# The last layer norm of a transformer layer moves from a VectorE pass into the store's PSUM evictions on ScalarE

## The chip, the cores and the metric

The kernel runs as one program on the 8 cores of one Trainium2 chip (trn2). Each core works on its own 2048 of the 16,384 tokens, with no exchange between cores. The metric is the device time in microseconds of the slowest core.

## The reference

One layer in fp32, input x of 2 x 8192 tokens x 1024 features:

```python
def _L0_attn_ref(x, ...):
    h = rmsnorm(x, attn_norm_w)
    x = x + linear_attention(h, Wq, Wk, Wv, Wo, attn_out_norm_w)   # 8 heads of 128, chunks of 128
    h = rmsnorm(x, mlp_norm_w)
    return x + jax.nn.silu(h @ Wgate) * (h @ Wup) @ Wdown
def _L0_ffn_ref(x, U1, V1, b1, U2, V2, b2):
    H = jax.nn.gelu((x @ U1) @ V1 + b1)
    return (H @ U2) @ V2 + b2

x = _layernorm(x + _L0_attn_ref(x, ...), axis=-1)
x = _layernorm(x + _L0_ffn_ref(x, ...), axis=-1)
```

The `_layernorm` has no weights: (x - mean) / sqrt(var + 1e-5). The change concerns the second one.

## The kernel before

Ahead of the tokens of its own, a core reads the tokens that precede them in the sequence (12 groups of 512), accumulates the state of the linear attention from them, and splits the large weights into a high and a low bf16 part. From then on it works on four tiles (`tl`, `NT` = 4) of 512 tokens (`TT`). Nearly all matmuls are three bf16 products that together stand for one fp32 product.

Within a tile the data lie feature-major: 128 features on the partitions, 512 tokens along the free dimension, eight such blocks (`KC`) for 1024 features. `x0` and `x1` are two such buffers; `A` is a large work buffer, whose four quarters are tracked as `A0` to `A3`; `ps0` to `ps7` are the PSUM banks. The order of the work in a tile is: transposes of K into `stage`, the attention in four chunks of 128 tokens, the output projection into `x1`, gate and up and down of the MLP, a layer norm into `A`, load and transpose of the next tile's input (`emit_intr_xg`), the low-rank feed-forward, whose sum is written to `x1`, and then the end of the tile:

```python
stats_ln(sb["x1"], X1K)
if tl + 1 < NT:
    stats_rms(sb["x0"], X0K, 4, 5, "rrep2")
    emit_qkv()
apply_ln(sb["x1"], X1K,
         lambda kc: sb["x1"][:, kc * TT:(kc + 1) * TT],
         X1K)
emit_store(tl)
```

`stats_ln` sums x and its squares over the eight blocks and then over the partitions (a matmul with a column of ones), works out the mean and the inverse deviation of each token as rows of 512 (`rowb` is 1/deviation, `rowc` is mean times that), and spreads both rows over 128 partitions: two matmuls with a row of ones into `ps2` and `ps3`, and two VectorE copies to `rrep` and `mrep`. `stats_rms` does the like for the next tile's first norm, and `emit_qkv` its three projections. `apply_ln` then makes a multiplication by `rrep` and a subtraction of `mrep` for each of the eight blocks, in place in `x1`. `emit_store` transposes `x1` back to token-major, four 128x128 blocks into one bank, evicts each bank with a VectorE copy to `A`'s last quarter, and after two banks has POOL issue the transfer of 128 tokens to `y`.

Every engine works through its own list in order. A helper (`Em.op`) puts a wait ahead of an instruction for each named resource that it reads or writes and that another instruction, on whatever engine or its own, still has to write or to read. The store's evictions all write the one resource `A3`, and the transfers to `y` read it. `v_op` records a VectorE operation (all show line 196 in the profile), `s_act` a ScalarE one (line 201), `mm` matmuls (line 182), `trs` transposes (line 190) and `dma` transfers (line 175).

Of the kernel before, what the change touches and what calls it, by code (L numbers as in the profile page):

```python
# [5 lines left out]
F32 = mybir.dt.float32  # L6
BF16 = mybir.dt.bfloat16
AF = mybir.ActivationFunctionType
ALU = mybir.AluOpType
# [6 lines left out]
TT = 512  # L16
NT = 4
TCORE = TT * NT
CPT = TT // 128
# [68 lines left out]
def build_nc():  # L88
# [29 lines left out]
    with ExitStack() as ctx:  # L118
        e = ctx.enter_context
        sb = {}  # L120
        for name, shape, dt in [
            ("A", [128, 16384], F32),
            ("x0", [128, 4096], F32), ("x1", [128, 4096], F32),
            ("hhb", [128, 8192], BF16),
            ("stage", [128, 4096], F32),
            ("wa", [128, 8192], BF16), ("wb", [128, 8192], BF16),
            ("sg", [128, 1024], F32),
            ("Ssb", [128, 1024], F32),
            ("att", [128, 1024], F32), ("on_", [128, 1024], F32),
            ("Pb", [128, 2048], BF16),  # L130
            ("sp0", [128, 512], F32), ("sp1", [128, 512], F32),
            ("ro", [128, 8], F32), ("ro2", [128, 8], F32),
            ("mask", [128, 128], F32), ("ident", [128, 128], F32),
            ("ta0", [128, 512], F32), ("ta1", [128, 512], F32),
            ("tb", [128, 512], F32), ("tc", [128, 512], F32),
            ("rrep", [128, 512], F32), ("mrep", [128, 512], F32),
            ("rrep2", [128, 512], F32),
            ("onesc", [128, 1], F32), ("onesr", [1, 128], F32),
            ("negc", [128, 1], F32), ("cu1c", [128, 2], F32),
            ("ceps", [128, 1], F32), ("cD", [128, 1], F32),  # L140
            ("cDV", [128, 1], F32), ("cNH", [128, 1], F32),
            ("g1c", [128, 8], F32), ("g2c", [128, 8], F32),
            ("b1c", [128, 32], F32), ("b2c", [128, 8], F32),
            ("gocol", [128, 1], F32),
            ("rq", [128, 4], F32), ("rcol", [128, 4], F32),
            ("Hb", [128, 3072], BF16),
        ]:
            sb[name] = e(nc.sbuf_tensor(name, shape, dt))
# [4 lines left out]
        def ap(g, off, dims):  # L153
            return bass.AP(_h(g), off, dims)

        def aap(off, dims):
            return bass.AP(_h(A), off, dims)
# [20 lines left out]
        def mm(items, reads=(), writes=()):  # L178
            def fn(ee, items=tuple(items)):
                last = None  # L180
                for (o, l, r, s, p) in items:
                    last = ee.matmul(o, l, r, start=s, stop=p)  # L182
                return last
            return E.op("T", fn, reads=reads, writes=writes)
# [9 lines left out]
        def v_op(name, *args, reads=(), writes=()):  # L194
            def fn(ee, name=name, args=args):
                return getattr(ee, name)(*args)  # L196
            return E.op("V", fn, reads=reads, writes=writes)

        def s_act(out, in_, func, bias=0.0, scale=1.0, reads=(), writes=()):
            def fn(ee):  # L200
                return ee.activation(out, in_, func, bias=bias, scale=scale)  # L201
            return E.op("S", fn, reads=reads, writes=writes)
# [11 lines left out]
        for nm_, (off_, n_, t_) in rawv.items():  # L214
# [18 lines left out]
             writes=["A0", "A1"])  # L233
# [96 lines left out]
            v_op("tensor_copy", sb[dst][:, :], ps[bcbank][:, :],  # L330
                 writes=[dst, f"ps{bcbank}"])

        def stats_ln(src, srcres):
            if isinstance(srcres, str):
                srcres = [srcres]
            for kc in range(KC):
                if kc == 0:
                    v_op("tensor_copy", sb["tc"][:, :], src[:, 0:TT],
                         reads=[srcres[kc % len(srcres)]], writes=["tc"])
                else:  # L340
                    v_op("tensor_add", sb["tc"][:, :], sb["tc"][:, :],
                         src[:, kc * TT:(kc + 1) * TT],
                         reads=[srcres[kc % len(srcres)]], writes=["tc"])
            for kc in range(KC):
                tsl = "ta0" if kc % 2 == 0 else "ta1"
                s_act(sb[tsl][:, :], src[:, kc * TT:(kc + 1) * TT], AF.Square,
                      reads=[srcres[kc % len(srcres)]], writes=[tsl])
                if kc == 0:
                    v_op("tensor_copy", sb["tb"][:, :], sb[tsl][:, :],
                         reads=[tsl], writes=["tb"])  # L350
                else:
                    v_op("tensor_add", sb["tb"][:, :], sb["tb"][:, :], sb[tsl][:, :],
                         reads=[tsl], writes=["tb"])
            mm([(ps[0][0:1, :], sb["onesc"][:, :], sb["tc"][:, :], True, True)],
               reads=["onesc", "tc"], writes=["ps0"])
            mm([(ps[1][0:1, :], sb["onesc"][:, :], sb["tb"][:, :], True, True)],
               reads=["onesc", "tb"], writes=["ps1"])
            s_act(rowa, ps[0][0:1, :], AF.Copy, scale=sb["cD"][0:1, 0:1],
                  reads=["cD"], writes=["mrep", "ps0"])
            s_act(rowb, ps[1][0:1, :], AF.Copy, scale=sb["cD"][0:1, 0:1],  # L360
                  reads=["cD"], writes=["rrep", "ps1"])
            v_op("tensor_mul", rowc, rowa, rowa, reads=["mrep"], writes=["tb"])
            v_op("tensor_sub", rowb, rowb, rowc, reads=["tb"], writes=["rrep"])
            s_act(rowb, rowb, AF.Ln, bias=sb["ceps"][0:1, 0:1],
                  reads=["ceps"], writes=["rrep"])
            s_act(rowb, rowb, AF.Exp, scale=sb["cNH"][0:1, 0:1],
                  reads=["cNH"], writes=["rrep"])
            v_op("tensor_mul", rowc, rowa, rowb,
                 reads=["mrep", "rrep"], writes=["tb"])
            mm([(ps[2][:, :], sb["onesr"][:, :], rowb, True, True)],  # L370
               reads=["onesr", "rrep"], writes=["ps2"])
            mm([(ps[3][:, :], sb["onesr"][:, :], rowc, True, True)],
               reads=["onesr", "tb"], writes=["ps3"])
            v_op("tensor_copy", sb["rrep"][:, :], ps[2][:, :], writes=["rrep", "ps2"])
            v_op("tensor_copy", sb["mrep"][:, :], ps[3][:, :], writes=["mrep", "ps3"])
# [15 lines left out]
        items = []  # L391
# [222 lines left out]
        def emit_store(tl):  # L614
            for c in range(CPT):
                for kcg in range(2):
                    bank = (c * 2 + kcg) % 4
                    items = []
                    for j in range(4):
                        kc = kcg * 4 + j  # L620
                        items.append((ps[bank][:, j * 128:(j + 1) * 128],
                                      ap(sb["x1"], kc * TT + c * 128, [[4096, 128], [1, 128]]),
                                      sb["ident"][:, :]))
                    trs(items, reads=X1K + ["ident"], writes=[f"ps{bank}"])
                    v_op("tensor_copy",
                         aap(12288 + c * 1024 + kcg * 512, [[16384, 128], [1, 512]]),
                         ps[bank][:, :], writes=["A3", f"ps{bank}"])
                dma("G", ap(y_t, (tl * TT + c * 128) * D, [[D, 128], [1, D]]),
                    aap(12288 + c * 1024, [[16384, 128], [1, 1024]]),
                    reads=["A3"])  # L630
# [6 lines left out]
        for tl in range(NT):  # L637
            for c in range(CPT):
                for hg in range(2):
                    bank = (c * 2 + hg) % 4  # L640
                    items = []
                    for j in range(4):
                        h = hg * 4 + j
                        items.append((ps[bank][:, j * 128:(j + 1) * 128],
                                      aap(K_OFF + h * TT + c * 128, [[16384, 128], [1, 128]]),
                                      sb["ident"][:, :]))
                    trs(items, reads=["A1", "ident"], writes=[f"ps{bank}"])
                    v_op("tensor_copy",
                         ap(sb["stage"], c * 1024 + hg * 512, [[4096, 128], [1, 512]]),
                         ps[bank][:, :], writes=[f"st{c}", f"ps{bank}"])  # L650

            for i in range(CPT):
                for bg in range(2):
# [339 lines left out]
                     ALU.add, ALU.add,  # L993
                     reads=["b2c", "A0"], writes=[f"x1k{oc2}", f"ps{bank}"])

            stats_ln(sb["x1"], X1K)
            if tl + 1 < NT:
                stats_rms(sb["x0"], X0K, 4, 5, "rrep2")
                emit_qkv()
            apply_ln(sb["x1"], X1K,  # L1000
                     lambda kc: sb["x1"][:, kc * TT:(kc + 1) * TT],
                     X1K)
            emit_store(tl)

        for s, v in sorted(E.cnt.items()):
# [56 lines left out]
```

How the kernel before makes its waits and increments, by code:

```python
            def run(ee):  # L1015
                for item in E.ops[key]:
                    if item[0] == "w":
                        ee.wait_ge(sems[item[1]], item[2])
                    else:
                        _, fn, sem, inc = item
                        fn(ee).then_inc(sems[sem], inc)
```

## Time and profile before

| | us |
|---|---|
| timed runs, two | 5293.15 and 5722.48 |
| their median | 5507.82 |
| the profiled execution | 5094.24 |
| its span on the slowest core | 5092.6 |
| spans of the eight cores | 5074.7 to 5092.6 |
| TensorE matmul busy (share of the span) | 4057.7 (80%) |
| VectorE busy | 1517.4 (30%) |
| ScalarE busy | 826.1 (16%) |
| POOL busy | 295.3 (6%) |

The rows of the profile name the engines PE (TensorE matmul), PEld (TensorE weight load), DVE (VectorE), ACT (ScalarE), POOL (GpSimd) and SP. A row `out<-in` names the buffers without their numbers, so `x` is `x0` or `x1`, and `ps` any bank. A busy share is an average over stages with different limits. An fp32 matmul shows as two records. The granted clock is a share of TensorE's 2.4 GHz.

### The profile page before, as it was taken

To read this page: it belongs to the slowest core of one execution; us is meant where nothing else is said; L and a number is where in the kernel's file an instruction comes from. 1 tells how busy PE (TensorE), PEld (TensorE's weight loads), DVE (VectorE), ACT (ScalarE), POOL (GpSimd) and SP (SyncE) were. 2 spreads that over 40 slices of the span, in tenths; PEclk is the share of its full clock that TensorE was granted. 3 is DMA by queue.
4 is the path that set the end of the run, shared out by engine and by line. 5 is a ranking of instruction groups with operands and counts; after the bars stand their busy time and mean duration, and the time that the engine had idled before them with its cause. 6 is when DMAs were issued, how large, how long until landed. Compare 5 with 4: busy or idle time off the path is not lost.

```text
span 5092.6 us, 49168 instructions; the slowest of 8 cores (5074.7 to 5092.6 us)
## 1 busy us (share of the span) xinstructions
PE 4057.7 (80%) x18698; PEld 1984.0 (39%) x18698; DVE 1517.4 (30%) x2164; ACT 826.1 (16%) x1085; POOL 295.3 (6%) x65
## 2 busy tenths in 40 slices
PE   4444543979799997877999888689997795999986
PEld 1221221764444443344444333434443344444432
DVE  4343443322322114233221232322213314322033
ACT  2222222100211003101110031111101401111022
POOL 1323323100000000000000000000000000000000
PEclk7776776989899998888999998889998897999997
DMA  4544545321233442213335422033353221333621
GB/s 154 205 186 181 215 183 205 116 83 56 85 104 104 85 95 69 66 42 91 100 106 93 91 66 76 29 104 99 100 99 75 75 72 45 83 99 91 108 75 42
DMA packets 688425, 515.98 MB, mean 101 GB/s; under 512 B 272905, under 2 KB 654913, under 8 KB 674370
## 3 DMA queue, kind: packets, MB, share of 16 engines
q1 hardware_dynamic: 675522, 428.94, 30.9%
q10 hardware_dynamic: 10368, 75.50, 3.6%
q0 software_dynamic: 2304, 8.39, 0.4%
q8 instruction: 153, 2.51, 0.2%
q14 instruction: 78, 0.64, 0.0%
HBM read 428.90 MB, written 83.89 MB: 101 GB/s over the span
## 4 chain that ended last, share of the span: by engine, by line
PE 70%; DVE 10%; DMA 6%; ACT 5%; POOL 5%; issue 3%; DVEq 0%; ACTq 0%; SPq 0%; POOLq 0%
PE ps L182 69%; POOL wb L206 5%; DVE on_ L196 2%; ACT wb L201 1%; DVE A L196 1%; DVE tb L196 1%; DVE ta L196 1%; DVE hhb L196 1%; ACT hhb L201 1%; DVE rq L196 1%; PE ps L190 1%; ACT x L201 1%; DMA l_wd<-wb 1%; DMA y<-A 1%; DMA l_wg<-wb 1%
## 5 line engine op out<-in xcount | busy, mean ns | idle before, releaser
L182 PE MATMUL ps<-hhb,wa 128*128 128x512 bf16 x3840 | 867.4, 384 | 0.0
L182 PE MATMUL ps<-hhb,wb 128*128 128x512 bf16 x3840 | 851.0, 379 | 0.0
L182 PE MATMUL ps<-hhb 128*128 128x512 bf16 x1728 | 427.9, 414 | 481.0 <-DVE hhb L196 419.6
L182 PEld LDWEIGHTS ps<-hhb,wa 128*128 128x128 bf16 x3840 | 379.2, 99 | 463.5 <-issue 21.7
L182 PEld LDWEIGHTS ps<-hhb,wb 128*128 128x128 bf16 x3840 | 375.7, 98 | 453.1
L182 PE MATMUL ps<-A,wb 128*128 128x512 bf16 (+2 forms) x2112 | 483.3, 390 | 10.4 <-DVE A L196 10.4
L182 PE MATMUL ps<-A,wa 128*128 128x512 bf16 (+1 forms) x1984 | 442.6, 386 | 32.7 <-DVE A L196 20.1
L182 PEld LDWEIGHTS ps<-hhb 128*128 128x128 bf16 x1728 | 179.4, 105 | 729.2 <-issue 560.6
L182 PEld LDWEIGHTS ps<-A,wb 128*128 128x128 bf16 (+1 forms) x2112 | 219.9, 107 | 269.2 <-issue 42.7
L182 PEld LDWEIGHTS ps<-A,wa 128*128 128x128 bf16 (+1 forms) x1984 | 198.8, 103 | 274.2 <-issue 59.0
L196 DVE TENSOR_TENSOR ta<-ps,rrep 128x512 f32<-128x512 f32 x128 | 88.5, 691 | 574.5 <-PE ps L182 574.5
L175 POOL DMA_DIRECT2D y<-A x16 | 8.7, 542 | 4133.6 <-DVE A L196 4133.6
L196 DVE TENSOR_TENSOR A<-A,ps 128x512 f32<-128x512 f32 x288 | 197.9, 687 | 160.8 <-PE ps L182 153.9
L182 PE MATMUL ps<-Pb,wa 128*128 128x512 bf16 x768 | 193.3, 390 | 51.8 <-ACT sp L201 44.7
L201 ACT ACTIVATE ta<-x 128x512 f32<-128x512 f32 x128 | 79.5, 628 | 835.8 <-DVE x L196 717.2
L201 ACT ACTIVATE A<-sp 128x512 bf16<-128x512 f32 x160 | 100.7, 630 | 693.3 <-DVE sp L196 686.7
L196 DVE TENSOR_TENSOR ta<-ps,x 128x512 f32<-128x512 f32 x32 | 22.1, 692 | 631.1 <-PE ps L182 631.1
L182 PE MATMUL ps<-Hb,wb 128*128 128x512 bf16 x768 | 188.8, 382 | 6.9 <-DVE Hb L196 5.8
L196 DVE TENSOR_TENSOR sp<-ps,rrep 128x512 f32<-128x512 f32 x136 | 94.0, 691 | 288.4 <-PE ps L182 288.4
L206 POOL TENSOR_TENSOR wb<-wa,wb 128x4096 bf16<-128x4096 f32 x18 | 142.9, 7938 | 344.5 <-ACT wb L201 266.3
L196 DVE TENSOR_TENSOR A<-sp,A 128x512 bf16<-128x512 f32 x160 | 110.7, 692 | 172.3 <-ACT A L201 172.3
L206 POOL TENSOR_TENSOR wb<-x,wb 128x4096 bf16<-128x4096 f32 x18 | 142.9, 7937 | 314.2 <-ACT wb L201 237.9
(128 smaller groups left out, 3064.6 us busy)
## 6 DMA issues: line engine op xcount, KB each, us to landing
stage<-xin SPq DMA_DIRECT2D x64, 512.0 KB, 4.6
wa<-h_wg SPq DMA_DIRECT2D x64, 512.0 KB, 4.1
wa<-l_wg SPq DMA_DIRECT2D x64, 512.0 KB, 5.3
wb<-h_wu SPq DMA_DIRECT2D x64, 512.0 KB, 4.1
wb<-l_wu SPq DMA_DIRECT2D x64, 512.0 KB, 5.4
wa<-h_wd SPq DMA_DIRECT2D x16, 1024.0 KB, 6.8
wa<-l_wd SPq DMA_DIRECT2D x16, 1024.0 KB, 11.0
wb<-h_wd SPq DMA_DIRECT2D x16, 1024.0 KB, 7.0
```

The source lines that it names most:

```text
L175: return E.op(eng, lambda ee, d=dst, s=src: ee.dma_start(d, s), reads=reads, writes=writes, dma=True)
L182: last = ee.matmul(o, l, r, start=s, stop=p)
L190: last = ee.transpose(o, i, idn)
L196: return getattr(ee, name)(*args)
L201: return ee.activation(out, in_, func, bias=bias, scale=scale)
L206: return getattr(ee, name)(*args)
```

## The change

Three things are changed.

- `stats_ln` gets a parameter `bcast`. For the second layer norm it is off: the two rows are not spread over the partitions. Instead each is turned into four columns of 128 tokens (`rcol2` and, negated, `mcol`), by four matmuls of 128x1 into `ps6` and four into `ps7` and two VectorE operations of 128x4.
- The second layer norm's `apply_ln` goes. In `emit_store` the eviction of the transposed bank becomes a ScalarE activation, Identity, with `rcol2` as scale and `mcol` as bias, one value for each partition, that is, for each token.
- The evictions of the transposed K at the beginning of a tile become ScalarE copies.

```diff
+            ("rcol2", [128, 4], F32), ("mcol", [128, 4], F32),
...
-        def stats_ln(src, srcres):
+        def stats_ln(src, srcres, bcast=True):
...
+            if not bcast:
+                items = []
+                for c in range(CPT):
+                    items.append((ps[6][:, c:c + 1],
+                                  ap(sb["rrep"], c * 128, [[512, 1], [1, 128]]),
+                                  sb["onesr"][0:1, 0:1], True, True))
+                mm(items, reads=["onesr", "rrep"], writes=["ps6"])
...
+                mm(items, reads=["onesr", "tb"], writes=["ps7"])
+                v_op("tensor_copy", sb["rcol2"][:, :], ps[6][:, 0:CPT],
+                     writes=["rcol2", "ps6"])
+                v_op("tensor_scalar", sb["mcol"][:, :], ps[7][:, 0:CPT],
+                     sb["negc"][:, 0:1], None, ALU.mult,
+                     reads=["negc"], writes=["mcol", "ps7"])
+                return
...
                     trs(items, reads=X1K + ["ident"], writes=[f"ps{bank}"])
-                    v_op("tensor_copy",
-                         aap(12288 + c * 1024 + kcg * 512, [[16384, 128], [1, 512]]),
-                         ps[bank][:, :], writes=["A3", f"ps{bank}"])
+                    s_act(aap(12288 + c * 1024 + kcg * 512, [[16384, 128], [1, 512]]),
+                          ps[bank][:, :], AF.Identity,
+                          scale=sb["rcol2"][:, c:c + 1], bias=sb["mcol"][:, c:c + 1],
+                          reads=["rcol2", "mcol"], writes=["A3", f"ps{bank}"])
...
                     trs(items, reads=["A1", "ident"], writes=[f"ps{bank}"])
-                    v_op("tensor_copy",
-                         ap(sb["stage"], c * 1024 + hg * 512, [[4096, 128], [1, 512]]),
-                         ps[bank][:, :], writes=[f"st{c}", f"ps{bank}"])
+                    s_act(ap(sb["stage"], c * 1024 + hg * 512, [[4096, 128], [1, 512]]),
+                          ps[bank][:, :], AF.Copy, writes=[f"st{c}", f"ps{bank}"])
...
-            stats_ln(sb["x1"], X1K)
+            stats_ln(sb["x1"], X1K, bcast=False)
             if tl + 1 < NT:
                 stats_rms(sb["x0"], X0K, 4, 5, "rrep2")
                 emit_qkv()
-            apply_ln(sb["x1"], X1K,
-                     lambda kc: sb["x1"][:, kc * TT:(kc + 1) * TT],
-                     X1K)
             emit_store(tl)
```

## Rows read from the trace of the kernel before

**Rows 1.** The page: the span, and the chain that ended last by engine.

```profile
span 5092.6 us, 49168 instructions; the slowest of 8 cores (5074.7 to 5092.6 us)
...
PE 70%; DVE 10%; DMA 6%; ACT 5%; POOL 5%; issue 3%; DVEq 0%; ACTq 0%; SPq 0%; POOLq 0%
PE ps L182 69%; POOL wb L206 5%; DVE on_ L196 2%; ACT wb L201 1%; DVE A L196 1%; DVE tb L196 1%; DVE ta L196 1%; DVE hhb L196 1%; ACT hhb L201 1%; DVE rq L196 1%; PE ps L190 1%; ACT x L201 1%; DMA l_wd<-wb 1%; DMA y<-A 1%; DMA l_wg<-wb 1%
```

**Rows 2.** Timeline, tile 0's end: start, duration, instruction, [idle before and its releaser].

```profile
2214.33 0.75 DVE L196 TENSOR_SCALAR A<-ps,rcol 128x512 f32<-128x512 f32 x1 [4.43 <-PE ps L182]
2214.99 0.68 DVE L196 TENSOR_TENSOR ta<-x,rrep 128x512 f32<-128x512 f32 x1
...
2226.93 0.69 DVE L196 TENSOR_TENSOR x<-ta,mrep 128x512 f32<-128x512 f32 x1
...
2227.76 5.00 PE L190 MATMUL ps<-ident,x 128*128 128x128 f32 x24 [13.54 <-DVE x L196]
2228.95 0.69 DVE L196 COPY A<-ps 128x512 f32<-128x512 f32 x1 [1.34 <-PE ps L190]
...
2231.15 0.70 POOL L175 DMA_DIRECT2D y<-A  x1 [1284.89 <-DVE A L196]
2234.39 0.69 DVE L196 COPY A<-ps 128x512 f32<-128x512 f32 x1 [3.88 <-DMA y<-A]
```

**Rows 3.** Timeline of the K transposes: tile 0's (three rows), then tile 1's.

```profile
1238.95 0.60 PE L190 MATMUL ps<-ident,A 128*128 128x128 f32 x4
...
1239.89 0.68 DVE L196 COPY stage<-ps 128x512 f32<-128x512 f32 x1
...
1240.12 2.81 PE L190 MATMUL ps<-ident,A 128*128 128x128 f32 x24 [0.57 <-DVE A L196]
...
2246.24 0.68 DVE L196 COPY stage<-ps 128x512 f32<-128x512 f32 x1
...
2251.45 2.02 PE L182 MATMUL ps<-A 128*128 128x128 f32 x16 [1.21 <-DVE stage L196]
```

**Rows 4.** Timeline of the statistics at tile 0's end, before the projections.

```profile
2069.32 2.04 PE L182 MATMUL ps<-rrep,onesr 1*128 1x512 f32 x2 [4.69 <-ACT rrep L201]
...
2073.78 0.42 DVE L196 COPY tb<-ta 128x512 f32<-128x512 f32 x1
...
2085.59 1.70 PE L182 MATMUL ps<-onesr,rrep 1*128 1x1 f32 x8
...
2087.39 0.16 DVE L196 COPY rcol<-ps 128x4 f32<-128x4 f32 x1 [7.48 <-PE ps L182]
```

**Rows 5.** Timeline: the store's first transposes of tiles 1 and 2; the last tile's end.

```profile
3228.84 4.53 PE L190 MATMUL ps<-ident,x 128*128 128x128 f32 x24 [13.54 <-DVE x L196]
...
4232.16 4.62 PE L190 MATMUL ps<-ident,x 128*128 128x128 f32 x24 [13.54 <-DVE x L196]
...
5051.91 2.04 PE L182 MATMUL ps<-rrep,onesr 1*128 1x512 f32 x2 [4.69 <-ACT rrep L201]
...
5069.14 4.28 PE L190 MATMUL ps<-ident,x 128*128 128x128 f32 x24 [13.48 <-DVE x L196]
5070.33 0.69 DVE L196 COPY A<-ps 128x512 f32<-128x512 f32 x1 [1.34 <-PE ps L190]
```

**Rows 6.** ScalarE's groups: count, busy us, mean ns, idle before and its releasers.

```profile
L201 ACT ACT_TABLE_LOAD x17 | 21.8, 1283 | 74.8 <-DVE sp L196 48.5 <-DMA stage<-xin 14.6 <-DVE rrep L196 7.7
L201 ACT ACTIVATE sp<-ps,gocol 128x512 f32<-128x512 f32 x32 | 21.7, 679 | 47.0 <-PE ps L190 47.0
...
L201 ACT ACTIVATE ta<-ps 128x512 f32<-128x512 f32 x32 | 19.1, 598 | 730.8 <-PE ps L182 730.8
...
L201 ACT ACTIVATE tc<-ps,ceps,cD 1x512 f32<-1x512 f32 x8 | 6.2, 770 | 24.0 <-PE ps L182 24.0
```

**Rows 7.** Windows: stretch, length, PE, PEld, DVE, ACT, POOL busy, granted clock, DMA share.

```profile
1246.00:1306.00 60.00, 38.59 (x276) 37.27 (x274) 23.53 (x36) 14.43 (x26) 0.00 (x0) 0.83 0.10 27
...
2252.00:2312.00 60.00, 39.75 (x278) 38.27 (x276) 23.51 (x36) 14.43 (x26) 0.00 (x0) 0.83 0.10 28
...
1373.00:1711.00 338.00, 337.93 (x1546) 153.36 (x1546) 87.29 (x127) 40.96 (x64) 0.00 (x0) 0.99 0.35 93
```

More of the change, by code:

```diff
@@ L369, in stats_ln @@
                  reads=["mrep", "rrep"], writes=["tb"])
+            if not bcast:
[5 more added lines that the diff above has]
+                mm(items, reads=["onesr", "rrep"], writes=["ps6"])
+                items = []
+                for c in range(CPT):
+                    items.append((ps[7][:, c:c + 1],
+                                  ap(sb["tb"], c * 128, [[512, 1], [1, 128]]),
+                                  sb["onesr"][0:1, 0:1], True, True))
+                mm(items, reads=["onesr", "tb"], writes=["ps7"])
[5 more added lines that the diff above has]
+                return
             mm([(ps[2][:, :], sb["onesr"][:, :], rowb, True, True)],
```

## The prediction

> **What bounds the kernel now.** The span is 5092.6 us and the profiled execution took 5094.24 us, so 1.6 us lie around it. The chain that ended last shows what sets it: TensorE carries 70% of the chain, VectorE 10%, DMA 6%, ScalarE 5% [rows 1]. The kernel is a string of dense TensorE stretches with seams between them, and the edits touch only seams. So I went next to the timeline, to the seam at the end of each tile, where the layer norm is applied and the tile is stored.
>
> There the reader sees TensorE wait. After the last V-projection group of tile 0's end, VectorE does its eviction at 2214.33, then the sixteen multiplies and subtracts of the layer norm, from 2214.99 to the last at 2226.93; only then do the store's transposes start, at 2227.76, and the row says that TensorE idled 13.54 us, released by VectorE's x [rows 2]. Nothing else runs: the transposes read x1, which those sixteen write. The same seam of tiles 1 and 2 has the same 13.54 us, and the last tile has 13.48 [rows 5]. After that the store is a serial loop of two evictions, POOL's DMA issue, and a landing: VectorE waits 3.88 us for the transfer of one 128 rows before it may evict the next, since all four share one resource name, A3 [rows 2]. Then come the eight evictions of the transposed K and the attention.
>
> **The change part by part.**
>
> *The sixteen VectorE operations go.* What remains between the projections and the first store eviction is seen at the one place of the trace where transposes follow the projections directly, the K transposes of tile 0: they start at 1238.95 and their first eviction at 1239.89, 0.94 us later [rows 3]. At the seam TensorE was done at 2227.76 - 13.54 = 2214.22. So the first eviction comes at about 2214.22 + 0.94 = 2215.16 where it came at 2228.95 [rows 2]: 13.8 us. The second transpose group has to wait for bank 1, which the last projection eviction frees at 2214.33 + 0.75 = 2215.08; in tile 0 the same wait was 0.57 us [rows 3], and it may cost some 0.1 here. I take 13.7 us a tile, three times: 41.1 us. The work does not go elsewhere as an extra instruction, because the scale and the bias ride on the eviction that the store needs anyway.
>
> *The statistics end in columns instead of rows.* Removed are two TensorE broadcasts and two VectorE copies of 128x512. Before, the first broadcast starts at 2069.32, and VectorE takes up its next work (the running sum of the other statistics) at 2073.78 [rows 4]. Added are two groups of four one-column matmuls. The same shape stands in the other statistics: eight records, 1.70 us, and the 128x4 copy after it starts 0.10 us behind and takes 0.16 [rows 4]. So 2069.32 + 2 x 1.70 + 0.10 + 0.16 = 2072.98: 0.8 us earlier, and TensorE waits for that sum before it can start the projections. Three tiles: 2.4 us. Below, were the new groups as long as the old, the gain is nothing.
>
> *The last tile* has no projections in between. Its transposes can follow the column groups on TensorE's own queue: 5051.91 + 3.4 = 5055.3, and the first eviction 1.19 us behind, as now (5070.33 - 5069.14), at 5056.5 instead of 5070.33 [rows 5]. The column copies, at 5055.6, are done by then. That is 13.8 us.
>
> *The store's evictions move to ScalarE*, with two operands that are columns. No row shows that form at 128x512, but three ScalarE rows that read PSUM bound it: with no column operand 598 ns (128x512), with one 679, with two 770 (one row of 512) [rows 6]. I take 0.77, by the row with two; VectorE took 0.69 [rows 2]. All eight of a tile are on the path, since the loop is serial: 8 x 0.08 x 4 tiles = 2.6 us lost. The end at 0.60 would be 2.9 us won. The Trainium skill, page "ScalarE: Activation LUTs", section "What ACT_TABLE_LOAD costs", states 186 ns + 0.833 ns per element and about 93 ns for each column operand; my estimate from it is 799 ns, against the 770 of the trace's row, which would make the loss 3.5 us instead of 2.6. The same page's "Rules for kernel authors" would leave multiply and add to VectorE; here VectorE's row is 0.69 in fp32, so the rule's saving is at most that 0.08 an eviction.
>
> What queues behind: ScalarE now waits for the y transfers where VectorE did, and behind it stand the K evictions and the attention's squares. TensorE needs those same evictions next in either kernel, so this wait only changes engines. The transfer itself and POOL's queue are untouched; from the issue at 2231.15 to the next eviction at 2234.39 are 3.2 us [rows 2].
>
> *The K evictions move to ScalarE*, a plain copy from PSUM: 0.60 by the square's row [rows 6] for VectorE's 0.68 [rows 3]. 8 x 0.08 x 4 = 2.6 us won if the evictions set the pace between the first at 2246.24 and the attention's first matmuls at 2251.45, ahead of which TensorE waited 1.21 us for them [rows 3]. If TensorE's transposes set it, nothing; if all of that wait goes, 4 x 1.21, some 5 us. Against the store's loss it cancels: I count both at zero, with -3 and +8 as bounds (the dear end of the store with nothing from K, the cheap end of both). The attention behind them is unaffected by what stood before it: the 60 us after tile 0's K phase, which had no such wait, and the 60 us after tile 1's have the same granted clock, 0.83, and TensorE 38.6 and 39.8 us busy [rows 7].
>
> **The sum:** 41.1 + 2.4 + 13.8 = 57 us. Bounds: the gain is at least the VectorE batch alone, from 2214.99 to 2226.93 + 0.69 = 2227.62 [rows 2], 12.6 us four times, less 3 for the slower evictions, 47 us; at most 57 + 8 = 65. By the profiled execution's own time: 5094.24 - 57 = 5037 us (5029 to 5047), 1.1% less. The two timed runs of the same kernel are far above the profiled one and far from each other, 5293.15 and 5722.48, with the median 5507.82, 8% above the profile; no row of the trace says why. Since the seams are waits of VectorE, I subtract the gain rather than scale it: 5507.82 - 57 = 5451, rounded to 5450.
>
> **The rivals.**
>
> *Table loads.* If Identity is not in the function table that is loaded at that point, ScalarE loads one before the store and another before the attention's logarithm: two of 1.283 us [rows 6] in three tiles and one in the last, 9 us. The gain is then 48 us: 5046 by the profile, 5460 by the median. For it: no Identity runs now. Against: copies and squares run between logarithms and exponentials without a load, 17 loads in all [rows 6]. The Trainium skill, same page, section "Table sets: the hidden batching unit", says that cheap functions, identity among them, are in every set; that speaks against it, and no run here shows it yet. Chance 0.07; still within 2%.
>
> *More than 2% faster.* 2% is 102 us, 45 more than the sum. Nothing in the touched seams holds them: the largest bound of the sum is 65, and what is left of a store is the serial loop of transfers, which stays. By the trace alone I give it 0.03. But medians of runs as wide as those shown can part by more than 2% from themselves: a pair nearer the profiled time gives about 5040 to 5300. Chance together 0.22.
>
> *Slower.* One mechanism could: the dense stretches, now with shorter pauses between them, being granted less clock. The gate and up stretch has 0.99 now, over 338 us [rows 7]. The chain holds 0.69 x 5092.6 = 3500 us of matmuls [rows 1]; the gain is eaten when they stretch by 57/3500 = 1.6%, and a loss of 2% needs (102 + 57)/3500 = 4.5%, a clock of about 0.945 in those stretches. Then 5196 by the profile, 5618 by the median. Against it: the pauses taken out are 55 of 5093 us, and long stretches already hold 0.99. For it: only that the timed runs are so long. Chance 0.10, the spread of runs included.
>
> *The change doesn't take effect*, since the store still waits for something as late as the layer norm: the column copies are done before the projections begin, and x1 is complete before them, so I find none. It would be 5094 and 5508. Chance 0.04.
>
> **How the numbers follow.** About 2% is what a measurement of this kernel can tell from no change. The likeliest, the whole wait gone, has 0.57; with table loads 0.07 and no effect 0.04 that makes 0.68 within 2%, 0.22 faster, 0.10 slower. Its own range is 5443 to 5461 by the median and 5029 to 5047 by the profile. For the runs to come the range must take in both scales: from 5029, the profile's time less the largest gain, to 5615, midway from the median to the slower run shown, with no gain at all.
>
> **What would show it right or wrong.** In the changed kernel's timeline the first transposes of a store should follow the last projection matmul within 1 us, with no wait on VectorE's x. ScalarE's Identity should be at 0.70 to 0.80 us, and table loads stay at 17. The y loop should keep its period (5.4 us between the first evictions of the first two parts, 2228.95 and 2234.39 [rows 2]), with ScalarE named as the one that waits. The attention should stay near 60 us with 0.83. The prediction is wrong if a wait of more than 2 us shows ahead of the store's first transposes, if the loads rise, or if the gate and up stretch has a clock well below 0.99.

## The result and the profile after

The changed kernel takes 0.9897 of the time before, 95% interval 0.9866 to 0.9928: 1.0% faster, clear of no change. The profiled execution went from 5094.24 to 5042.57 us, the span of the slowest core from 5092.6 to 5041.0, the median core by 54 us (from 5084.2 to 5030.2). Over all runs the medians are 5090.91 (27 runs, 5039.86 to 5762.98) and 5289.33 before (26 runs); they lie farther apart than the change accounts for, because in many executions of either kernel one die runs at a lower granted clock, and the ratio leaves those out.

The page of the changed kernel, the span and the chain that ended last:

```profile
span 5041.0 us, 49141 instructions; the slowest of 8 cores (5023.6 to 5041.0 us)
...
PE 69%; DVE 9%; DMA 7%; ACT 6%; POOL 6%; issue 3%; ACTq 0%; DVEq 0%; SPq 0%; POOLq 0%
```

VectorE's share of the chain fell from 10 to 9% and DMA's rose from 6 to 7% [rows 1]: the pass is off the chain, and the transfers to `y` hold 40.7 us of it where they held 35.1. The helpers are one line further down in this file: 183 for matmuls, 191 transposes, 197 VectorE, 202 ScalarE.

The timeline of the seam at tile 0's end, to be read against [rows 2]:

```profile
2214.65 0.60 PE L191 MATMUL ps<-ident,x 128*128 128x128 f32 x4
2214.93 0.75 DVE L197 TENSOR_SCALAR A<-ps,rcol 128x512 f32<-128x512 f32 x1 [4.43 <-PE ps L183]
2215.35 0.78 ACT L202 ACTIVATE A<-ps,mcol,rcol 128x512 f32<-128x512 f32 x1 [130.59 <-PE ps L191]
2215.82 2.38 PE L191 MATMUL ps<-ident,x 128*128 128x128 f32 x20 [0.57 <-DVE A L197]
2216.55 0.78 ACT L202 ACTIVATE A<-ps,mcol,rcol 128x512 f32<-128x512 f32 x1 [0.42 <-PE ps L191]
2217.97 0.69 POOL L176 DMA_DIRECT2D y<-A  x1 [1269.12 <-ACT A L202]
2221.15 1.70 ACT L202 ACTIVATE A<-ps,mcol,rcol 128x512 f32<-128x512 f32 x2 [3.82 <-DMA y<-A]
```

The first transposes have no idle time ahead of them; before it was 13.54 us. The first eviction comes 0.70 us after them, while VectorE still evicts the last projection group. From there on only the engine has changed: two evictions, an issue, and a wait of 3.82 us for the landing.

The statistics ahead of it (two rows of one-column matmuls, the two small copies, VectorE's next work), against [rows 4], and the last tile's end, against [rows 5]:

```profile
2071.09 1.84 PE L183 MATMUL ps<-onesr,rrep 1*128 1x1 f32 x8 [4.69 <-ACT rrep L202]
...
2072.80 1.84 PE L183 MATMUL ps<-onesr,tb 1*128 1x1 f32 x8
...
2074.75 0.22 DVE L197 TENSOR_SCALAR mcol<-ps,negc 128x4 f32<-128x4 f32 x1 [1.55 <-PE ps L183]
2074.92 0.43 DVE L197 COPY tb<-ta 128x512 f32<-128x512 f32 x1
...
5013.68 1.83 PE L183 MATMUL ps<-onesr,rrep 1*128 1x1 f32 x8 [4.69 <-ACT rrep L202]
...
5017.15 4.69 PE L191 MATMUL ps<-ident,x 128*128 128x128 f32 x24
...
5018.37 1.70 ACT L202 ACTIVATE A<-ps,mcol,rcol 128x512 f32<-128x512 f32 x2 [4.83 <-PE ps L191]
```

From the first of these matmuls to VectorE's next work are 3.83 us, where it was 4.46. In the last tile the first eviction comes 5018.37 - 5013.68 = 4.69 us after them, where it was 18.42.

ScalarE's groups, with the two new ones, against [rows 6]:

```profile
L202 ACT ACTIVATE A<-ps,mcol,rcol 128x512 f32<-128x512 f32 x32 | 24.9, 778 | 450.1 <-PE ps L191 399.1 <-DMA y<-A 49.1
L202 ACT ACT_TABLE_LOAD x17 | 21.8, 1283 | 75.2 <-DVE sp L197 49.1 <-DMA stage<-xin 14.4 <-DVE rrep L197 7.7
...
L202 ACT ACTIVATE stage<-ps 128x512 f32<-128x512 f32 x32 | 17.9, 595 | 134.7 <-PE ps L191 132.4 <-ACT stage L202 0.4
```

The attention's 60 us of tile 1, a window as in [rows 7]:

```profile
2237.80:2297.80 60.00, 40.33 (x280) 38.82 (x280) 22.80 (x34) 15.01 (x27) 0.00 (x0) 0.83 0.09 27
```

The Identity with two columns takes 778 ns, the copy 595, there are still 17 table loads, and the attention has the granted clock that it had, 0.83. One thing is new. The timeline of the end of tile 2 (its store stands ahead of the last tile's attention):

```profile
4187.31 0.36 SPq L176 DMA_DIRECT2D wb<-h_wo  x1
4187.76 0.78 ACT L202 ACTIVATE A<-ps,mcol,rcol 128x512 f32<-128x512 f32 x1 [131.07 <-PE ps L191]
4187.77 0.53 SPq L176 DMA_DIRECT2D wb<-l_wo  x1
...
4190.30 0.53 POOL L176 DMA_DIRECT2D y<-A  x1 [969.32 <-ACT A L202]
4198.24 1.71 ACT L202 ACTIVATE A<-ps,mcol,rcol 128x512 f32<-128x512 f32 x2 [8.50 <-DMA y<-A]
```

Two loads of 1 MB each for the output projection go out at 4187.31 and 4187.77; the first transfer to `y` follows at 4190.30, and ScalarE waits 8.50 us for its landing; for the other eleven transfers that it waits for on this core it is 3.57 to 3.82 us, and once 4.58. All eight cores show it: the longest landing is 7.4 to 7.9 us on each (2.9 to 4.0 for the same transfer before), and the four issues of that store take 20.4 to 21.2 us from first to last, where other stores take 15.8 to 17.0.

**How the kernels below are compared.** The time at which the first store begins differs by 19 us from core to core of one execution (2198.7 to 2218.0 in the changed kernel), from the work on the preceding tokens, and the span carries that along. So next to the times I give the interval from the first transfer to `y` of one tile to that of the next: the start of POOL's issue row, tile 1 minus tile 0, tile 2 minus 1, tile 3 minus 2 (the last has no next input to load, so it is shorter), each as the median of the eight cores of the one profiled execution. A change made to a seam shows in each of them once. Between the cores of one execution such an interval can differ by 4 us; where that comes from is shown in experiment 2.

| | tile 0 to 1 | 1 to 2 | 2 to 3 |
|---|---|---|---|
| before | 1000.7 | 1000.0 | 838.2 |
| changed | 986.2 | 986.7 | 830.5 |
| difference | -14.5 | -13.3 | -7.7 |

### The profile page after: what moved, and what is told of

Read it like the earlier page. It is cut to its first block, busy times and chain, and to the rows that moved or that the text cites. A ratio compares the mean times of both kernels' runs of the same rounds, so it can differ in the third digit from the quotient of the medians.

```text
span 5041.0 us, 49141 instructions; the slowest of 8 cores (5023.6 to 5041.0 us)
## 1 busy us (share of the span) xinstructions
PE 4054.4 (80%) x18746; PEld 1990.7 (39%) x18746; DVE 1427.4 (28%) x2036; ACT 868.6 (17%) x1149; POOL 295.4 (6%) x65
## 4 chain that ended last, share of the span: by engine, by line
PE 69%; DVE 9%; DMA 7%; ACT 6%; POOL 6%; issue 3%; ACTq 0%; DVEq 0%; SPq 0%; POOLq 0%
PE ps L183 69%; POOL wb L207 6%; DVE on_ L197 2%; ACT wb L202 2%; DVE tb L197 1%; DVE rq L197 1%; DVE hhb L197 1%; DVE A L197 1%; ACT hhb L202 1%; ACT x L202 1%; PE ps L191 1%; DMA l_wd<-wb 1%; DMA y<-A 1%; DVE ta L197 1%; ACT A L202 1%
## 5 line engine op out<-in xcount | busy, mean ns | idle before, releaser
L183 PE MATMUL ps<-A,wa 128*128 128x512 bf16 (+1 forms) x1984 | 436.0, 382 | 32.4 <-DVE A L197 20.4
```

## The experiments

The theory: the VectorE pass stood whole on the path, and its absence is the gain; the engine of the evictions and the shorter statistics hardly matter; what the third interval lacks is lost to the late landing. The rivals: ScalarE's evictions carry a good part of it; the late landing has another cause.

**1. Half of the pass left out, in the kernel before.** Its eight subtractions are missing, so the output lacks the subtraction of the mean; evictions and statistics are as before.

```diff
+                if not sub:
+                    v_op("tensor_mul", dst_ap_fn(kc), src[:, kc * TT:(kc + 1) * TT], sb["rrep"][:, :], ...)
+                    continue
```

> The kernel before, with the eight multiplications of the last layer norm kept and its eight subtractions left out (the output lacks the subtraction of the mean). Theory: the VectorE pass stands whole on the path, so half of it gives half: eight times 0.69 to 0.80 us in each of four tiles, 22 to 26 us less than before, span about 5068, and the store's first transposes wait about 7 us on VectorE's x instead of 13.5. Rival, the gain comes from the move of evictions to ScalarE or from the shorter statistics: no change, 5090 to 5094, since both are as before here.

Measured: 5081.76, 5082.35 and 5084.78 us, and this timeline at tile 0's end:

```profile
2219.33 6.25 DVE L196 TENSOR_TENSOR x<-x,rrep 128x512 f32<-128x512 f32 x8
2225.73 4.72 PE L190 MATMUL ps<-ident,x 128*128 128x128 f32 x24 [7.17 <-DVE x L196]
```

The wait ahead of the store is 7.17 us, 6.4 less than before, in all three seams: the pass and nothing else is what TensorE waits for, and the rival, which wanted no change, falls. But the time fell by only 9.5 to 12.5 us (15 on the median core) where 22 to 26 were expected: the theory's size was missed. The intervals are 1000.7, 996.7 and 833.5: the first has not moved at all, the others by 3.3 and 4.7. Something behind the seam gave back a part. The attention is one place: from its first matmul to the output projection it takes 73.9 us in tile 1 (median of the cores; 70.3 before, 70.4 in the changed kernel). Its matmuls show why. The second chunk of tile 1's attention, with pairs that take 0.39 us elsewhere:

```profile
2269.63 0.46 PE L182 MATMUL ps<-A,att 128*128 128x128 f32 x2 [1.92 <-DVE att L196]
...
2270.60 0.60 PE L182 MATMUL ps<-A,att 128*128 128x128 f32 x2
...
2272.27 0.63 PE L182 MATMUL ps<-A,att 128*128 128x128 f32 x2
...
2274.46 0.39 PE L182 MATMUL ps<-A,att 128*128 128x128 f32 x2
```

The window of the attention's 60 us:

```profile
2249.35:2309.35 60.00, 39.25 (x257) 38.02 (x258) 22.24 (x33) 13.83 (x25) 0.00 (x0) 0.80 0.09 27
```

From 2270.6 on a pair takes 0.60 to 0.63 us until it is back at 0.39 at 2274.46: the granted clock between these two times is 0.55, near its lower level (1.2 of 2.4 GHz). Over the 60 us it is 0.80, not 0.83, and 257 matmul records fit in, not 278 to 280.

**2. Twelve and four operations of the pass.** The same edit with four of the sixteen left out, and with only four multiplications left (the output lacks the rest).

> The kernel before, with four of the sixteen VectorE operations of the last layer norm left out (half the blocks lack the subtraction of the mean). Theory: the seam gets shorter by what is left out, 4 x 0.80 = 3.2 us, and the tile with it, except where the changed pause puts a piece of the attention under TensorE's lower clock; so the wait ahead of the store is 10.3 us, and the interval from the first transfer of tile 0's store to that of tile 1's is 997.5 us (1000.7 before), or up to 3.5 us more with an attention that is longer than 70 us. Rival, the gain is simply proportional: 997.5 and 996.8 us in both intervals, and the attention at 70 us as before.

> The kernel before, with only four of the sixteen VectorE operations left (four multiplications; the output lacks the rest). Theory: wait ahead of the store 4 us, the interval 1000.7 - 9.6 = 991 us, or up to 3.5 us more where the attention falls under the lower clock and is longer than 70 us. Rival, proportional: 991 and 990.4 us in both intervals, and the attention at 70 us.

Measured: 5088.23 us with twelve operations and 5111.26 with four. The second figure comes from two cores, whose third interval is 884 and 881 us where the other six have 827 to 830: their down projection there takes 203.5 us at a granted clock of 0.81, on the others 167.8 at 1.00. In the first two intervals these two cores are like the others, so the table, with the rows above, uses those and the attention of tile 1:

| VectorE operations in the pass | wait ahead of the store | tile 0 to 1 | tile 1 to 2 | attention of tile 1 |
|---|---|---|---|---|
| 16 (before) | 13.5 | 1000.7 | 1000.0 | 70.3 |
| 12 | 10.4 | 1000.7 | 1000.1 | 71.0 |
| 8 | 7.2 | 1000.7 | 996.7 | 73.9 |
| 4 | 4.0 | 994.0 | 992.7 | 70.2 |
| 0 (changed) | 0 | 986.2 | 986.7 | 70.4 |

The wait falls by 3.2 us for each four operations, as the seam alone would have it. The intervals don't follow in step: the first eight operations bring nothing in the first interval, the last four 7.8 us (of which the changed kernel's shorter statistics and K phase are some 1.5). The waits are the ones expected, but these medians fit neither the theory nor the rival: 1000.7 and 994.0 came with attentions of 71.0 and 70.2 us. The attention accounts for 3.6 us of what is given back with eight operations, but for only 0.7 of 3.1 with twelve.

The rest lies in the output projection and the down projection of the MLP. On some cores both are longer, and that is so in the kernel before too. Two of its cores in tile 1, core 4 and then core 7, each with the output projection and then the down projection (columns as in [rows 7]):

```profile
2310.65:2363.43 52.78, 43.16 (x192) 19.08 (x193) 20.15 (x32) 9.85 (x16) 0.00 (x0) 0.92 0.36 99
2708.12:2875.89 167.77, 165.92 (x769) 75.07 (x769) 11.33 (x17) 0.79 (x2) 0.00 (x0) 1.00 0.50 91
...
2318.64:2372.74 54.10, 44.47 (x193) 19.43 (x194) 20.14 (x32) 9.87 (x16) 0.00 (x0) 0.88 0.34 94
2718.08:2888.68 170.60, 168.75 (x769) 75.73 (x769) 11.32 (x17) 0.80 (x2) 0.00 (x0) 0.98 0.49 89
```

The longer ones have the lower granted clock: 0.88 for 0.92, and 0.98 for 1.00. In every kernel the down projection of tile 1 is either 167.8 us on a core or 169.5 to 170.6. With the cores parted by that, and the attention subtracted from the interval of tile 0 to 1 (medians):

| VectorE operations in the pass | cores of eight with the longer down projection, tile 1 / tile 2 | interval without the attention, shorter | the same, longer |
|---|---|---|---|
| 16 (before) | 3 / 3 | 930.1 | 933.1 |
| 12 | 6 / 7 | 927.1 | 930.0 |
| 8 | 7 / 8 | 924.0 | 926.8 |
| 4 | 5 / 3 | 920.6 | 924.1 |
| 0 (changed) | 0 / 2 | 915.6 | - |

Among like cores the interval falls by 2.7 to 3.4 us for each four operations, much as the wait does. So the saving of the seam is proportional, and what is given back is time at the lower clock, in the attention and in these two projections. With twelve, eight and four operations most cores had the longer ones, with sixteen and none most had the shorter; together with the attention that hid the first eight. What decides which a core has is not shown, and there is one profiled execution of each kernel.

**3. The store's evictions back on VectorE**, in the changed kernel: one tensor_scalar with both columns in place of the activation.

```diff
-                    s_act(aap(...), ps[bank][:, :], AF.Identity,
-                          scale=sb["rcol2"][:, c:c + 1], bias=sb["mcol"][:, c:c + 1], ...)
+                    v_op("tensor_scalar", aap(...), ps[bank][:, :],
+                         sb["rcol2"][:, c:c + 1], sb["mcol"][:, c:c + 1], ALU.mult, ALU.add, ...)
```

> The changed kernel, with the store's evictions as VectorE tensor_scalar (multiply by one column, add the other) in place of the ScalarE activation; the pass stays away and the K evictions stay on ScalarE. Theory: the engine of the eviction hardly matters, the absent pass does: within 3 us of the changed kernel, 5038 to 5045 us. Rival, the move to ScalarE carries a good part of the gain (VectorE being the late engine): 5060 or more.

Measured: 5051.6 and 5053.88 us, some 10 above the changed kernel; the intervals, 986.5, 986.4 and 831.0, are within 0.5 of it. The two readings differ because the slowest core began its first store 3 us later than the slowest of the changed kernel, with nothing changed ahead of it, and had 989.6 and 989.9 in its first two intervals, 3 us above the median core each: it has the longer down projection of experiment 2 in both (170.5 us). The theory's 5038 to 5045 was missed, and the rival's 5060 was not reached; by the intervals the engine of the eviction is worth nothing that can be told apart from the scatter of the cores. Its row:

```profile
L197 DVE TENSOR_SCALAR A<-ps,rcol,mcol 128x512 f32<-128x512 f32 x32 | 25.9, 809 | 53.2 <-DMA y<-A 49.5 <-DVE A L197 2.3 <-PE ps L191 1.4
```

It takes 809 ns, so with the two columns in it VectorE is no faster than ScalarE with 778. One store takes 16.4 us from first to last issue, 0.4 more.

**4. The K evictions, undone and alone.** In the changed kernel they go back to VectorE; in the kernel before they alone go to ScalarE.

```diff
-                    s_act(ap(sb["stage"], ...), ps[bank][:, :], AF.Copy, writes=[f"st{c}", f"ps{bank}"])
+                    v_op("tensor_copy", ap(sb["stage"], ...), ps[bank][:, :], writes=[f"st{c}", f"ps{bank}"])
```

> The changed kernel, with the K evictions back on VectorE. Theory: ScalarE's eviction is 0.60 us for 0.69 and the K phase 0.7 to 0.8 us shorter for it, so putting it back costs 4 times 0.7, 3 us, 5044 us; with it VectorE can evict K while ScalarE still holds the store's waits, but TensorE needs the banks in order, so nothing more. Rival: with the K evictions on the same queue as the waits for y, ScalarE was the late one, and VectorE, free of them, starts K earlier: 5 us or more gained, below 5036.

> The kernel before, with only the K evictions moved to ScalarE; the pass and the store on VectorE stay. Theory: 3 us less than before, 5089 to 5092, the wait of 13.5 us on VectorE's x unchanged at each store. Rival, the move of K alone carries a good part of the gain: 5080 or less.

Measured: undone, 5051.05 to 5065.41 us, a ratio of 0.9923 to the kernel before (0.9895 to 0.9951), with intervals of 986.5, 988.3 and 830.2; alone, 5091.18 us with 999.9, 1000.2 and 837.3 and the wait of 13.5 us as before. The 5044 expected of the first was missed. In its profiled execution (5062.68) the slowest core begins its first store at 2237 us: in tile 0 two cores have a granted clock of 0.76 in the output projection, where core 0 has 0.88, and take some 20 us more to that store. By the intervals both are within 2 us a tile of the kernel that they start from, and neither rival holds. From the last issue of a store to the attention's first matmul are 4.6 us before, 3.8 to 4.1 changed, 3.9 to 4.2 undone: once the VectorE queue is free of the store, its K evictions are about as quick to the end as ScalarE's.

**5. The output projection's weights later**, in the last tile only: the second half waits for the K evictions, which write `st3`.

```diff
-                load_hl("wo", cb * 512, 512, KC, D, buf)
+                load_hl("wo", cb * 512, 512, KC, D, buf,
+                        after=["st3"] if cb == 1 and tl + 1 == NT else [])
```

> The changed kernel, with the second half of the output projection's weights, in the last tile only, loaded after the K evictions instead of at once when its buffer comes free. Theory: in the changed kernel these two loads of 1 MB are issued 3 us ahead of the first transfer to y of the store before, and hold its landing up, 7.8 us instead of 2.9; without them the twelve waits for y are all 3.6 us, and the span is 4 to 5 us shorter, about 5036. Rival, the late landing has another cause (other cores, HBM): the wait of 8.5 us stays and so does the time, 5041. Against both: were the load too late, TensorE would wait for it before the projection of the last tile.

Measured: 5036.32 and 5036.8 us, and at the same store (the slowest core here is core 7):

```profile
4191.03 0.53 POOL L176 DMA_DIRECT2D y<-A  x1 [973.14 <-ACT A L202]
4194.07 1.70 ACT L202 ACTIVATE A<-ps,mcol,rcol 128x512 f32<-128x512 f32 x2 [3.60 <-DMA y<-A]
...
4206.95 0.53 POOL L176 DMA_DIRECT2D y<-A  x1 [4.78 <-ACT stage L202]
4211.50 0.36 SPq L176 DMA_DIRECT2D wb<-h_wo  x1
```

The wait is 3.60 us, the four issues take 15.9 us, and the third interval falls from 830.5 to 823.6 while the others stay (986.2, 986.7). So the two loads were what held the transfer up, as the theory had it. They cost the changed kernel 6.9 us in this tile: 4.6 to 4.9 in the store, and the attention of the last tile is at 69.8 us, 1.4 less than with them. No wait for the late weights appeared: the output projection of that tile takes 53.1 us in both.

**6. A name for each quarter of the store**, so that an eviction no longer waits for the transfer before it; the attention's first write to that part of `A` waits for all four.

```diff
-                          reads=["rcol2", "mcol"], writes=["A3", f"ps{bank}"])
+                          reads=["rcol2", "mcol"], writes=[f"A3y{c}", f"ps{bank}"])
...
-                    reads=["A3"])
+                    reads=[f"A3y{c}"])
...
-                          AF.Copy, reads=[spl], writes=["A3"])
+                          AF.Copy, reads=[spl], writes=["A3"] + [f"A3y{k}" for k in range(CPT)])
```

> The changed kernel, with a resource name of its own for each of the four quarters that the store evicts, so that an eviction no longer waits for the transfer of the quarter before; the attention's writes wait for all four. Theory: after the pass is gone the seam's rest is the serial loop, three waits of 3.6 us or more in each tile, 11 us a tile and 16 in the one with the late landing; evictions and transposes then run on at 6 to 7 us a store, 40 to 50 us less: 4992 to 5002. Rival, the waits only move (the transposes on TensorE at half clock, the K evictions behind, the transfers crowding each other): half of that or less, above 5020.

Measured: 4997.66, 5000.95 and 5002.82 us, 41 less than the changed kernel. Tile 0's store:

```profile
2218.70 0.78 ACT L202 ACTIVATE A<-ps,mcol,rcol 128x512 f32<-128x512 f32 x1 [130.60 <-PE ps L191]
2219.17 2.95 PE L191 MATMUL ps<-ident,x 128*128 128x128 f32 x24 [0.57 <-DVE A L197]
2219.90 5.56 ACT L202 ACTIVATE A<-ps,mcol,rcol 128x512 f32<-128x512 f32 x7 [0.42 <-PE ps L191]
2221.32 0.69 POOL L176 DMA_DIRECT2D y<-A  x1 [1268.75 <-ACT A L202]
...
2225.36 5.03 ACT L202 ACTIVATE stage<-ps 128x512 f32<-128x512 f32 x8
2226.01 0.53 POOL L176 DMA_DIRECT2D y<-A  x1 [1.06 <-ACT stage L202]
```

Eight evictions run on in 6.8 us, and the four issues lie within 4.7 us where it was 16. The intervals are 979.3, 976.4 and 813.5: 6.9, 10.3 and 17.0 less than the changed kernel, for a store that is 11.3 us shorter, 16 in tile 2. That is the 40 to 50 us of the theory, at its lower end. A part is given back here too: the attention is at 72.1, 71.8 and 71.4 us, and in tile 1 seven of the eight cores have the longer down projection of experiment 2; the eighth has an interval of 976.0, 10.2 less than the changed kernel.

**7. Both of the last two.**

> The changed kernel with both: a resource name for each quarter of the store, and the last tile's second half of the output projection's weights after the K evictions. Theory: with the names nothing in the seam waits for a landing any more, so the later weights give nothing on top: 4997 to 5003, as with the names alone. Rival, the store's transfers and the weights still slow something else down (K's evictions, the attention): 3 to 5 us less than the names alone.

Measured: a ratio of 0.9808 to the kernel before, interval 0.9791 to 0.9825, and 4992.55 to 5007.22 us; tile intervals 979.2, 976.3, 813.5. That is the store's names alone; the later weights add nothing once no eviction waits for a landing. As the theory had it. This version is 1.9% faster than the kernel before, and no better than the names alone.

## Why the prediction was right or wrong

**The mechanism was right, and the sum of 57 us nearly so**: 52 us were measured on the profiled executions and 54 on the median core. What failed are the level from which the sum was subtracted (5507.82), the resolution of 2% that called the gain no change, and one clause of the sum; each follows below. By terms:

- *The pass.* The row of the K transposes, the one place where transposes followed projections directly, stood in for the future seam and named it well: 0.94 us from transposes to eviction, 0.70 measured, and the bank's wait of 0.57 came as in its row. From the end of TensorE's last projection matmul (2214.22 before; the start of the transposes in the changed kernel) to the first eviction, 14.73 us became 0.70: 14.0 us a tile, where 13.7 were taken.
- *The statistics.* 0.8 us predicted, 0.63 measured: the four one-column matmuls that follow a wait take 1.84 us rather than the 1.70 of their row, and the scaled copy 0.22 rather than 0.16.
- *The last tile.* 13.8 predicted, 18.42 - 4.69 = 13.7 measured.
- *Store and K on ScalarE.* 770 ns taken, 778 measured; the store loses 0.3 us between its first and last issue, and 0.4 ahead of the first, where the second eviction waits for its transposes. The K phase wins 0.5 to 0.8 us. They cancel, as counted. The estimate from the Trainium skill ("ScalarE: Activation LUTs", section "What ACT_TABLE_LOAD costs") was 799 ns; the trace differs from it by 21 ns, and the row with two columns was the better stand-in.
- *Table loads.* 17, as before: the rival falls. The Trainium skill's rule (the same page, section "Table sets: the hidden batching unit"), identity in every set, agrees with it: the 32 Identity activations added no load.

**What failed in the sum is one clause**, a term put at nothing: "The transfer itself and POOL's queue are untouched". POOL's queue was untouched, the transfer was not. The pass had kept 17 us between the loads of the output projection (4218.71 before, in the last tile) and the first transfer of the store (4235.47); without it they lie 3 us apart, and one landing became 4.9 us later. Experiment 5 shows the cause and its price, 6.9 us in that tile. The prediction looked at what is queued on POOL and ScalarE, and not at what SP would have in flight at the new time of the store.

**What was luck** is that the rest arrived whole. The prediction held that "the attention behind them is unaffected by what stood before it", from two stretches with 0.83. Experiment 1 refutes that as a rule: with half the pass left the attention takes 73.9 us, and experiment 2 shows the output and down projections at two lengths besides. In the changed kernel the attention of tile 1 happens to be at 70.4 us, and no core has the longer down projection in that tile (three had it before). Nothing in the prediction could tell that.

**What failed in the forecast is the scale.** 5450 was put down because two runs with the median 5507.82 had been shown, and the gain was subtracted from it. The profiled execution, at 5094.24, was the better level, and the sum made against it, 5037, is 0.1% from the 5042.57 of the changed kernel's profile. The text saw the gap of 8%, said that no row explained it, and still took the median as its level; the range had to span both for that reason. It holds the median of 5090.91, and the point of 5450 does not come near it. The step that put a gain of 1.1% among "no change", since "about 2% is what a measurement of this kernel can tell", failed as well: with these runs the interval is 0.6% wide, from 0.9866 to 0.9928, so 1.0% is told from nothing, and a forecast of "faster, by 1%" was what the sum supported.

**The rival of a clock that falls in dense stretches** did not come about by the change: the gate and up stretch is at 0.99 on every core, as before. The rival of no effect falls with the first row of the seam.

## What to carry to other kernels

A pass that every later instruction of a seam waits for is worth its whole length in that seam (13.5 us here), and it can ride on an eviction that has to be made anyway; the engine that makes the eviction matters little beside that (778 and 809 ns). When a pause goes, look at what else is in flight at the new time: a transfer that landed in 2.9 us may take 7.8 behind two loads of 1 MB. And look at what is left in the seam: here one shared resource name for four independent quarters still held 41 us, nearly as much as the pass. And compare like cores, stage by stage, before a saving is called lost or proportional.

## What the runs showed that was not expected

A shorter wait in a seam need not shorten the tile by as much. Taking the pass from sixteen to twelve and eight operations shortened the wait by 3.2 and 6.4 us and the median first interval by nothing; the step from four to none gave 7.8 us. The seam itself gave what it should, as the cores of one kind show; the rest is TensorE's granted clock behind it. The attention alternates short runs of matmuls with waits of about 5 us for VectorE, and the clock falls around the end of such a wait (0.52 from 2281 to 2288 in the kernel with eight operations, whose wait of 4.80 us ended at 2281.66). In that kernel it was down once more in parts of two of the four chunks (0.63 us a pair of matmuls, not 0.39), and the attention took 73.9 us instead of 70.3; the down projection took 170.5 us on most of its cores, at 0.98, instead of 167.8 at 1.00. So a saving of a few microseconds ahead of such stages is measured through where the clock happens to rise and fall behind it. What sets that place is not settled here.
